# A four-layer graph network on one core: the hops of the second nucleus step from two exact float32r parts, with the widened adjacency kept in DRAM

## The chip, the cores and the metric

The kernel runs on one core of a Trainium2 chip. The metric is the device time of one execution in microseconds (us), here the median of three. The engines are TensorE (PE in the rows, with its weight loads as PEld), VectorE (DVE), ScalarE (ACT), GpSimd (POOL) and SyncE (SP), which only issues DMAs.

## The reference, cut to what matters

Four layers work on `x` [2048, 512] and a 0/1 adjacency [2048, 2048]. Each adds its result to its input and normalises the rows. The third layer takes two steps; in each the rows `Xf` are summed over neighbours ("a hop") and the rows `Xa` are weighted by a sparse softmax (top-p, "a nucleus"). Hops are linear, so the kernel multiplies by `U1s` first and hops later.

```python
S = S + jnp.eye(n); R = S / jnp.clip(S.sum(axis=1, keepdims=True), 1e-12)
for s in range(2):
    A = _adj_from_feats(Xa, W1, W2, W3)      # softmax over the fewest entries that hold 0.9
    Xf = R @ Xf
    Xa = A @ Xa
    Z = Z + (Xf @ U1s[s] + Xa @ U2s[s])
...
output = jnp.matmul(adj, x @ weight) + bias  # the fourth layer
```

## The kernel before

The 2048 rows are cut into 16 tiles of 128. Twelve phases follow each other with a barrier between them; within a phase every engine runs a list written by hand, and semaphores hold the lists together. The transposed adjacency `k.AT` stays in SBUF as fp8 (0 and 1 are exact in it).

**Where full precision is needed, float32 values are split.** Two ways are in use. `sum_and_normalise` (phases `l1` and `l3`) and `normalised_sum` split each value into two float32r parts (`split_exactly`) and multiply them by float32r slots of the adjacency; ScalarE widens a slot of 512 columns of one tile row from `AT` just ahead of use (L977), and a slot is overwritten as soon as TensorE is through with it. Three quarters of the sum go slot by slot (L784), the last one tile by tile with all 16 slots in place (L793). The hops in `second_nucleus_step` use three bf16 parts instead (`k.X3`) with `AT` as fp8 weights.

**The second nucleus step** (L1503 on) runs two things together. The selection: VectorE takes the tiles in eight pairs. For each pair, `select(p)` halves an interval with passes over E (L1958), looks inside it (L1986, L1988), and keeps the weights (`keep`, `settle`, L2018). It starts with L2023; L2029 needs a search that ScalarE made ahead (L1774). In its second halving it finds the largest logit of a later tile (`find_top`, L1949), which TensorE must have made by then, in the middle of `apply` of the pair just settled. GpSimd's `agree(t)` is a partition reduction (L1928) that `settle` waits for.

The hops: 32 of them, 16 for the first hop and 16 for the second. TensorE's `hop(m)` adds the row itself (L1664, an identity times the parts), the neighbours (L1667), and for m < 16 one addend (L1672, m is then the tile). ScalarE copies a hop out to one of three `obuf` (L1806). For m < 16 GpSimd splits it (`split_hop`, L1920 to L1923) and SP stores the parts to DRAM, `hop_parts`; `load_parts` fetches all of them once after hop 15, ahead of hop 16. TensorE's order is: four logits, `HOPS_FIRST` = 10 hops, then for each pair `apply` of its two tiles (L1681, L1688), and `HOPS_AFTER[p]` hops.

SP's list for hop m is `store_hop(m)`: an addend for hop m+2, then a wait for the parts of m, then their store. GpSimd's list has 7 splits, `agree(0)`, `agree(1)`, 3 splits, and so on: `agree` of the next pair always ahead of this pair's splits.

Of the kernel before, what the change touches and what calls it, by code (L numbers as in the profile page):

```python
# [101 lines left out]
class Kept:  # L102


    def __init__(self, nc):
        self.nc = nc
        room = Room(nc, (nc.sbuf_base + 31) // 32 * 32)
        self.AT = room.take("AT", [P, NT, N], F8)
        self.ident = room.take("ident", [P, P], F32)
        self.identb = room.take("identb", [P, P], BF16)  # L110
# [13 lines left out]
        self.X3 = room.take("X3", [P, NT, PARTS, D], BF16)  # L124
# [33 lines left out]
def sum_neighbours(nc, out, AT, parts, i):  # L158

    for j in range(NT):  # L160
        for p in range(PARTS):
            last = nc.tensor.matmul(out, AT[:, j, DS(i * P, P)], parts[:, j, p, :],
                                    start=j == 0 and p == 0, stop=j == NT - 1 and p == PARTS - 1)
    return last


# [19 lines left out]
def prepare_and_score(nc, k, adjT, gat, x, W_seq, a1, a2, s1_rows):  # L186
# [5 lines left out]
    raw = [room.take(f"raw{u}", [P, N], F32) for u in range(RING)]  # L192
    ones = room.take("ones", [P, 1], BF16)
# [39 lines left out]
    with ExitStack() as ctx:  # L233
# [33 lines left out]
        def _(pool):  # L267
            nc.gpsimd.memset(k.ident[:], 0.0).then_inc(ident_made, 1)
            pool.wait_ge(ident_made, 1)
            nc.gpsimd.affine_select(out=k.ident[:], in_=k.ident[:], compare_op=ALU.not_equal, fill=1.0, base=0,  # L270
                                    pattern=[[-1, P]], channel_multiplier=1).then_inc(ident_made, 1)
            pool.wait_ge(ident_made, 2)
            nc.gpsimd.tensor_copy(k.identb[:], k.ident[:])
# [5 lines left out]
        def _(pe):  # L279
# [27 lines left out]
            pe.wait_ge(ident_made, 2)  # L307
# [501 lines left out]
def hop_sums(nc, pe, outs, slots, parts, slot_ready, slot_used, split, summed, kept):  # L809


    for q in range(NQ):
# [5 lines left out]
        for j in range(NT):  # L818
            pe.wait_ge(slot_ready, q * NT + j + 1)
# [6 lines left out]
    pe.wait_ge(slot_ready, NQ * NT)  # L826
# [4 lines left out]
def normalised_sum(nc, k, adj, x1):  # L831
# [26 lines left out]
    with ExitStack() as ctx:  # L858
# [20 lines left out]
        @block.tensor  # L879
        def _(pe):  # L880
            hop_sums(nc, pe, ps, slots, X2, slot_ready, slot_used, split, summed, kept)
# [42 lines left out]
def sum_and_normalise(nc, k, name, base, bias_row, out, keep):  # L924
# [4 lines left out]
    slots = room.take(f"{name}_slots", [P, NT, QW], F32R)  # L929
# [9 lines left out]
    slot_ready = nc.alloc_semaphore(f"{name}_slot_ready")  # L939
    slot_used = nc.alloc_semaphore(f"{name}_slot_used")  # L940
# [7 lines left out]
    with ExitStack() as ctx:  # L948
# [19 lines left out]
        @block.tensor  # L968
        def _(pe):
            hop_sums(nc, pe, ps, slots, X2, slot_ready, slot_used, split, summed, kept)  # L970

        @block.scalar
        def _(act):
            def widen(s):
                q, j = s // NT, s % NT
                slot_free(act, s, slot_used, summed)
                nc.scalar.copy(slots[:, j, :], k.AT[:, j, q * QW:(q + 1) * QW]).then_inc(slot_ready, 1)  # L977

# [6 lines left out]
            for q in range(2, NQ):  # L985
                for j in range(NT):
                    widen(q * NT + j)
                    if j % QT == QT - 1:
                        root((q - 2) * QT + j // QT)
            for t in range(NT - 2 * QT, NT):  # L990
                root(t)

# [28 lines left out]
def logit_factors(nc, k, s, kH, kL, Xa, W1, W2, W3, q_rows, U_out, U_on, out_rows, beta, raised):  # L1021
# [14 lines left out]
    rest = [room.take(f"lf{s}_rest{u}", [P, D], F32) for u in range(SLOTS)]  # L1036
# [22 lines left out]
    on_cast = nc.alloc_semaphore(f"lf{s}_on_cast")  # L1059
    on_kept = nc.alloc_semaphore(f"lf{s}_on_kept")  # L1060
    vec = nc.alloc_semaphore(f"lf{s}_vec")
    with ExitStack() as ctx:
# [80 lines left out]
        def _(act):  # L1143
# [7 lines left out]
            for t in range(NT):  # L1151
# [6 lines left out]
                if s == 0:  # L1158
# [4 lines left out]
                    act.wait_ge(on_summed, t + 1)  # L1163
                    nc.scalar.copy(k.X3[:, t, 0, :], psOn[:]).then_inc(on_cast, 1)
# [7 lines left out]
        def _(dve):  # L1172
# [3 lines left out]
            for t in range(NT):  # L1176
# [8 lines left out]
                if s == 0:  # L1185
# [1097 lines left out]
```

## Time and profile before

| what | us |
|---|---|
| median of 3 runs (2678.54 to 2683.79) | 2680.32 |
| profiled execution, its own time | 2683.34 |
| its span, first to last instruction | 2681.6 |
| phase l1, 924 to 1048 | 124 |
| second nucleus step, 1686 to 2449 | 763 |
| combine_and_support, 2449 to 2555 | 106 |
| phase l3, from 2555 | 126 |

Start times in rows count from the start of the span. The number before a releaser's name, in brackets or behind the bar, is the idle time ahead of an instruction and who ended it. SPq rows are DMA issues.

### The profile page before, as it was taken

How to read it: one execution, taken by the hardware profiler on the slowest of the kernel's cores; microseconds unless marked ns; L12 is line 12 of the kernel's file. 1: busy time of each engine (PE TensorE's matmuls, PEld its weight loads, DVE VectorE, ACT ScalarE, POOL GpSimd, SP SyncE). 2: the span in 40 equal slices, each digit the busy share in tenths (PEclk: the TensorE clock that was granted, in tenths of full speed). 3: DMA queues.
4: the chain of work that ended last, by engine and by line, in shares of the span. 5: the costliest groups of instructions: out<-in, count | busy, mean ns of one | idle time of the engine just before them, and what ended most of it. 6: DMA issues, size and time to landing. Idle time of an engine off the chain costs nothing. (4 is left out here: it accounts for less than half of the span.)

```text
span 2681.6 us, 31711 instructions
## 1 busy us (share of the span) xinstructions
PE 2367.3 (88%) x12496; PEld 1525.6 (57%) x12496; DVE 1689.3 (63%) x2373; ACT 1238.6 (46%) x1671; POOL 342.2 (13%) x249
## 2 busy tenths in 40 slices
PE   8789599999669997996999799899995999995899
PEld 4568599999437785553555355444442444442377
DVE  6830399998474333436556112699999999842845
ACT  5520689997132131222223111556888888410342
POOL 0000033333017200000000000153320000001100
PEclk9889799999889998997999899899997999997999
DMA  8040222220126113220000111111103000004512
GB/s 314 18 195 1 84 85 85 85 85 29 48 80 222 64 44 122 95 77 28 20 19 19 64 55 51 45 62 36 36 20 115 17 18 16 20 16 154 195 41 90
DMA packets 83263, 192.42 MB, mean 72 GB/s; under 512 B 11153, under 2 KB 15249, under 8 KB 78737
## 3 DMA queue, kind: packets, MB, share of 16 engines
q1 hardware_dynamic: 80800, 186.12, 19.6%
q10 hardware_dynamic: 2304, 4.20, 0.4%
q8 instruction: 98, 1.61, 0.2%
q14 instruction: 61, 0.49, 0.1%
HBM read 126.84 MB, written 63.44 MB: 71 GB/s over the span
## 5 line engine op out<-in xcount | busy, mean ns | idle before, releaser
L600 PE MATMUL hd_ps<-hd_V,hd_B 128*128 128x198 bf16 x4096 | 359.6, 249 | 33.4 <-DVE hd_B L556 33.4
L600 PEld LDWEIGHTS hd_ps<-hd_V,hd_B 128*128 128x128 fp8e4 x4096 | 356.2, 98 | 36.8 <-DVE hd_B L556 20.7
L614 ACT ACTIVATE hd_B<-hd_s1b,steep_s 128x2048 fp8e4<-128x2048 f32 x176 | 334.8, 1988 | 31.1 <-PE hd_ps L600 27.8
L1667 PE MATMUL n_banks<-X,AT 128*128 128x512 bf16 x1536 | 337.4, 379 | 0.0
L1688 PE MATMUL n_banks<-X,n_WT 128*128 128x512 f32 x512 | 253.9, 648 | 36.0 <-ACT n_WT L1785 36.0
L1667 PEld LDWEIGHTS n_banks<-X,AT 128*128 128x128 fp8e4 x1536 | 150.5, 98 | 182.4 <-issue 1.9
L573 DVE TENSOR_SCALAR hd_B<-hd_s1b,minus_s 128x2048 fp8e4<-128x2048 f32 x80 | 146.5, 1896 | 142.1 <-DMA hd_s1b<-s_rows 142.1
L1382 PE MATMUL n_banks<-X,n_WT 128*128 128x512 f32 x512 | 229.7, 596 | 7.0 <-ACT n_WT L1421 7.0
L488 PE MATMUL lo_ps<-lo_V,AT 128*128 128x264 bf16 x1536 | 182.7, 281 | 25.1 <-ACT C L480 12.9
L1688 PEld LDWEIGHTS n_banks<-X,n_WT 128*128 128x128 f32 x512 | 102.8, 209 | 154.6 <-issue 133.7
L784 PE MATMUL l_ps<-l_X,l_slots 128*128 128x512 f32 x768 | 177.6, 394 | 6.6 <-DVE l_X L777 6.6
L488 PEld LDWEIGHTS lo_ps<-lo_V,AT 128*128 128x128 fp8e4 x1536 | 149.4, 97 | 58.4 <-ACT C L480 13.2
L977 ACT CAST l_slots<-AT 128x512 fp32r<-128x512 fp8e4 x128 | 76.0, 620 | 199.6 <-PE l_ps L784 103.1
L784 PEld LDWEIGHTS l_ps<-l_X,l_slots 128*128 128x128 f32 x768 | 146.2, 191 | 38.4 <-ACT l_slots L977 7.8
L1382 PEld LDWEIGHTS n_banks<-X,n_WT 128*128 128x128 f32 x512 | 93.8, 191 | 110.3 <-issue 100.0
L556 DVE TENSOR_TENSOR hd_B<-hd_B,AT 128x2560 int32<-128x2560 int32 (+1 forms) x48 | 143.6, 2992 | 20.5 <-ACT hd_B L614 20.5
L1958 DVE SCALAR_TENSOR_TENSOR n_tie<-n_E,n_pairs 128x2048 bf16<-128x2048 f32 x53 | 131.7, 2484 | 1.7
L1958 DVE SCALAR_TENSOR_TENSOR n_rank<-n_E,n_pairs 128x2048 f16<-128x2048 f32 x53 | 128.5, 2424 | 0.0
L85 DVE TENSOR_SCALAR kH<-lf_psK 128x128 fp32r<-128x128 f32 x32 | 9.3, 291 | 183.3 <-PE lf_psK L1134 183.3
L1745 ACT ACTIVATE n_unused<-n_E,n_ones,n_found 128x2048 fp8e4<-128x2048 f32 x56 | 117.3, 2094 | 4.7
L154 PE MATMUL lf_psOn<-lf_u_on,lf_xT 128*128 128x512 f32 x256 | 118.4, 605 | 0.0
L1751 ACT ACTIVATE n_unused<-n_E,n_ones,n_found 128x2048 fp8e4<-128x2048 f32 x56 | 117.2, 2092 | 2.4 <-ACT n_found L1774 0.4
(266 smaller groups left out, 3565.2 us busy)
## 6 DMA issues: line engine op xcount, KB each, us to landing
raw<-in_adjT SPq DMA_DIRECT2D x16, 1024.0 KB, 6.3
hd_s1b<-s_rows SPq DMA_DIRECT2D x16, 1024.0 KB, 6.5
ns_raw<-in_adj SPq DMA_DIRECT2D x64, 256.0 KB, 2.9
values<-lo_V SPq DMA_DIRECT2D x16, 792.0 KB, 11.5
hd_V<-values SPq DMA_DIRECT2D x16, 792.0 KB, 4.4
l_rows<-x SPq DMA_DIRECT2D x32, 256.0 KB, 2.7
hop_parts<-n_parts SPq DMA_DIRECT2D x16, 384.0 KB, 2.5
X<-hop_parts SPq DMA_DIRECT2D x1, 6144.0 KB, 19.7
```

The lines of the kernel that those rows point to most:

```text
L154: last = nc.tensor.matmul(out, xT[:, f, :], w[:, f, :], start=first and f == 0, stop=final and f == FT - 1)
L488: last = nc.tensor.matmul(out[:, c, 0:HC], k.AT[:, j, i * P:(i + 1) * P], V[:, c * HALF:(c + 1) * HALF, j, p, DC:2 * DC], start=j == 0 and ...
L556: return nc.vector.tensor_tensor(bits, bits, k.AT[:, a:b, :].rearrange("p j i -> p (j i)").bitcast(I32), ALU.bitwise_and)
L573: last = nc.vector.tensor_scalar(B[h % 2][:, j, :], s1b[h % 2][:], gat.minus_s2[:, j, h:h + 1], None, ALU.is_ge, saturate=False)
L600: last = nc.tensor.matmul(ps[q][:, i // 2, (i % 2) * PARTS * BOTH:(i % 2 + 1) * PARTS * BOTH], B[h % 2][:, j, (q * QT + i) * P:(q * QT + i ...
L614: last = nc.scalar.activation(B[h % 2][:, j, :], s1b[h % 2][:], ACT.Sigmoid, bias=gat.steep_s2[:, j, h:h + 1], scale=STEEP, saturate=False)
L784: last = nc.tensor.matmul(outs[:, n, :], slot[:, n * P:(n + 1) * P], parts[:, p, :], start=first and p == 0, stop=final and p == HALVES - 1)
L1382: last = nc.tensor.matmul(psA[t % SLOTS], WT[c % 2][:, b, :], k.X[:, j, :], start=j == 0, stop=j == NT - 1)
L1667: last = nc.tensor.matmul(out, k.AT[:, j, node * P:(node + 1) * P], k.X3[:, j, n, :], start=False, stop=m >= NT and j == NT - 1 and n == P ...
L1688: last = nc.tensor.matmul(psO[xa_out(t) % 2], WT[c % 2][:, b, :], k.X[:, j, :], start=j == 0, stop=j == NT - 1)
L1745: ch.add(nc.scalar.activation(unused[:], E[t // PAIR % 2][t % PAIR][:], ACT.Sign, bias=minus_one, scale=scale(t, r), accum_out=col(t, sign ...
L1958: ch.add(nc.vector.scalar_tensor_tensor(out, E[p % 2][a][:], mid[:, a:a + 1], E[p % 2][a][:], ALU.is_ge, ALU.mult, accum_out=above[:, a:a ...
```

## The change

- The hops of the second nucleus step take two float32r parts (`k.X2`) and float32r weights: 2 identity products and 32 of neighbours instead of 3 and 48. GpSimd splits with two operations instead of four. The parts that are stored and loaded again are 512 KB a tile instead of 384 KB.
- The float32r weights come from DRAM. In `l1` ScalarE stores every slot that it widened to a new tensor `wide` (64 stores of 256 KB); `load_columns(m)` fetches the 128 columns of hop m from it, 1 MB in pieces of 512 bytes, into one of two buffers. SP issues it in `store_hop(m - 2)`, ahead of the addend.
- `l3` no longer widens. Its first quarter is loaded in `combine_and_support` (16 DMAs on SP), the others by DMAs on ScalarE's queue when slots come free. The space of `AT` is used for these buffers and for W.
- `HOPS_FIRST` is 13, `HOPS_AFTER` is (3, 0, 3, 3, 3, 3, 3, 1). GpSimd's first group has 9 splits ahead of `agree(0)` and 4 behind `agree(1)`. ScalarE's first copies stand at other places between its search rounds.
- In `logit_factors` 0 VectorE splits straight from PSUM; ScalarE's cast goes.

```diff
-    HOPS_FIRST = 10
-    HOPS_AFTER = (3, 3, 1, 3, 3, 3, 3, 3)
+    HOPS_FIRST = 13
+    HOPS_AFTER = (3, 0, 3, 3, 3, 3, 3, 1)
+    COLUMNS = 2
...
+            def load_columns(m):
+
+                if m >= COLUMNS:
+                    sp.wait_ge(out_summed, m - COLUMNS + 1)
+                i = m % NT
+                sp.dma_start(columns[m % COLUMNS][:].bitcast(F32),
+                             wide[i // QT, :, :, i % QT * P:(i % QT + 1) * P]).then_inc(columns_in[m % COLUMNS], 16)
+
             def store_hop(m):
+                if m + COLUMNS < 2 * NT:
+                    load_columns(m + COLUMNS)
                 if m + 2 < NT:
                     load_addend(m + 2)
                 if m < NT:
                     sp.wait_ge(parts_ready, m + 1)
...
-                for n in range(PARTS):
-                    nc.tensor.matmul(out, k.identb[:], k.X3[:, node, n, :], start=n == 0, stop=False)
+                for n in range(HALVES):
+                    nc.tensor.matmul(out, k.identr[:], k.X2[:, node, n, :], start=n == 0, stop=False)
+                pe.wait_ge(columns_in[m % COLUMNS], 16 * (m // COLUMNS + 1))
                 for j in range(NT):
-                    for n in range(PARTS):
-                        last = nc.tensor.matmul(out, k.AT[:, j, node * P:(node + 1) * P], k.X3[:, j, n, :], start=False,
-                                                stop=m >= NT and j == NT - 1 and n == PARTS - 1)
+                    for n in range(HALVES):
+                        last = nc.tensor.matmul(out, columns[m % COLUMNS][:, j, :], k.X2[:, j, n, :], start=False,
+                                                stop=m >= NT and j == NT - 1 and n == HALVES - 1)
...
                 ch.link(nc.gpsimd.tensor_copy(parts[:, 0, :], rows))
-                ch.link(nc.gpsimd.tensor_tensor(rows, rows, parts[:, 0, :], ALU.subtract))
-                ch.link(nc.gpsimd.tensor_copy(parts[:, 1, :], rows))
-                nc.gpsimd.tensor_tensor(parts[:, 2, :], rows, parts[:, 1, :], ALU.subtract).then_inc(parts_ready, 1)
+                nc.gpsimd.tensor_tensor(parts[:, 1, :], rows, parts[:, 0, :].bitcast(F32),
+                                        ALU.subtract).then_inc(parts_ready, 1)
...
-            for m in range(HOPS_FIRST - 3):
+            for m in range(HOPS_FIRST - 4):
                 split_hop(m)
             agree(0)
             agree(1)
-            for m in range(HOPS_FIRST - 3, HOPS_FIRST):
+            for m in range(HOPS_FIRST - 4, HOPS_FIRST):
                 split_hop(m)
...
             def widen(s):
                 q, j = s // NT, s % NT
                 slot_free(act, s, slot_used, summed)
+                if fetched:
+                    if q:
+                        act.dma_start(slots[:, j, :].bitcast(F32), wide[q, :, j, :]).then_inc(slot_in[j], 16)
+                    return
+                if q:
+                    act.wait_ge(slot_stored[j], 16 * q)
                 nc.scalar.copy(slots[:, j, :], k.AT[:, j, q * QW:(q + 1) * QW]).then_inc(slot_ready, 1)
+                if s:
+                    store_slot(s - 1)
```

TensorE at the first hops of the second nucleus step, before and then now:

```order
710 L1664 MATMUL n1_banks<-X3_58,identb_51 128x512 x3
711 L1667 MATMUL n1_banks<-X3_58,AT_49 128x512 x48
712 L1672 MATMUL n1_banks<-n1_addend0_15943,n1_diagonal_15945 128x512
713 L1664 MATMUL n1_banks<-X3_58,identb_51 128x512 x3
714 L1667 MATMUL n1_banks<-X3_58,AT_49 128x512 x48
```

```order
710 L1698 MATMUL n1_banks<-X2_57,ident_50 128x512 x2
711 L1702 MATMUL n1_banks<-X2_57,n1_columns0_16091 128x512 x32
712 L1707 MATMUL n1_banks<-n1_addend0_16099,n1_diagonal_16101 128x512
713 L1698 MATMUL n1_banks<-X2_57,ident_50 128x512 x2
714 L1702 MATMUL n1_banks<-X2_57,n1_columns1_16092 128x512 x32
```

A hop has 34 products of its parts where it had 51, and it reads a columns buffer instead of `AT`.

SP's queue around hops 8 to 11 of the changed kernel. The L1629 rows are `load_columns`; those shown are for hops 11, 12 and 13. The L1639 rows are the stores of parts 8, 9 and 10:

```order
358 L1639 DMA hop_parts<-n1_parts_16098 128x1024
359 L1629 DMA n1_columns1_16092<-wide 128x16x128
360 L1622 DMA n1_addend1_16100<-x2U 128x512
361 L1639 DMA hop_parts<-n1_parts_16098 128x1024
362 L1629 DMA n1_columns0_16091<-wide 128x16x128
363 L1622 DMA n1_addend0_16099<-x2U 128x512
364 L1639 DMA hop_parts<-n1_parts_16098 128x1024
365 L1629 DMA n1_columns1_16092<-wide 128x16x128
```

The columns of hop 12 (row 362) stand behind the store of part 9 (row 361), which waits for GpSimd's split 9; the list before had only addends in those places.

GpSimd in the changed kernel, the splits around `agree(0)` and `agree(1)` (the x2 row); the CAST of row 188 begins split 9:

```order
183 L1961 CAST n_parts<-n_obuf_16097 128x512
184 L1962 TENSOR_TENSOR n_parts<-n_obuf_16097,n_parts 128x512
185 L1968 ISA
186 L1968 ISA n_bad_all<-n_bad 128x1 x2
187 L71 ISA
188 L1961 CAST n_parts<-n_obuf_16095 128x512
189 L1962 ISA
190 L1962 TENSOR_TENSOR n_parts<-n_obuf_16095,n_parts 128x512
```

Before, the row behind `agree(1)` began split 7 of ten; now it begins split 9 of thirteen.

## Rows read from the trace of the kernel before

**Rows 1.** The second nucleus step in one window: busy time and count by engine, TensorE's clock, DMA share, GB/s.

```profile
1686.00:2449.00 763.00, 684.83 (x2560) 328.06 (x2560) 637.90 (x855) 503.36 (x804) 117.77 (x80) 0.93 0.10 35
```

**Rows 2.** VectorE in order of time: the first instruction of pairs 0, 1, 4, 5, and the last settle.

```profile
1711.57 0.16 DVE L2023 TENSOR_SCALAR n_goal<-n_mass 128x2 f32<-128x2 f32 x1
...
1825.18 0.15 DVE L2023 TENSOR_SCALAR n_goal<-n_mass 128x2 f32<-128x2 f32 x1
...
2070.67 0.15 DVE L2023 TENSOR_SCALAR n_goal<-n_mass 128x2 f32<-128x2 f32 x1
...
2146.61 0.15 DVE L2023 TENSOR_SCALAR n_goal<-n_mass 128x2 f32<-128x2 f32 x1
...
2377.17 0.16 DVE L2018 RECIPROCAL n_rnorm<-n_norm 128x1 f32<-128x1 f32 x1 [0.89 <-DVE n_W L1266]
```

**Rows 3.** Waits in the step: us in total, times, longest.

```profile
DVE n_pairs L2029 <- ACT n_found L1774: 10.4, 3, 5.0
```

**Rows 4.** VectorE in order of time: a late and a just timely `find_top`.

```profile
1841.34 2.29 DVE L1949 TENSOR_REDUCE n_top<-n_banks 128x1 f32<-128x2048 f32 x1 [1.52 <-PE n_banks L1650]
...
2082.33 2.29 DVE L1949 TENSOR_REDUCE n_top<-n_banks 128x1 f32<-128x2048 f32 x1
```

**Rows 5.** TensorE in order of time: two hops' starts, and the last three hops' first and last rows.

```profile
1733.68 0.81 PE L1664 MATMUL n_banks<-X,identb 128*128 128x512 bf16 x3
...
1745.55 0.81 PE L1664 MATMUL n_banks<-X,identb 128*128 128x512 bf16 x3
...
2412.20 0.81 PE L1664 MATMUL n_banks<-X,identb 128*128 128x512 bf16 x3
...
2434.86 10.52 PE L1667 MATMUL n_banks<-X,AT 128*128 128x512 bf16 x48
```

**Rows 6.** The chain that ended last, in phase l3.

```profile
2556.72 88.92 PE l_ps L784 x384
2645.66 0.63 ACT l_slots L977
...
2646.43 29.29 PE l_ps L793 x128
```

**Rows 7.** GpSimd in order of time: two operations of a split.

```profile
1785.76 0.61 POOL L1920 CAST n_parts<-n_obuf 128x512 bf16<-128x512 f32 x1 [2.74 <-DMA hop_parts<-n_parts]
1786.45 1.16 POOL L1921 TENSOR_TENSOR n_obuf<-n_obuf,n_parts 128x512 f32<-128x512 f32 x1
```

**Rows 8.** VectorE's passes over E (L1958): ns of the shortest, median and longest.

```profile
L1958 DVE SCALAR_TENSOR_TENSOR n_tie<-n_E,n_pairs x53: 2340/2351/3271, 1712.0 to 2334.3; 128x2048 bf16<-128x2048 f32 x53
```

**Rows 9.** DMA queue, 1685 to 1690, the first qT loads: packets, MB, share of 16 engines.

```profile
q1 hardware_dynamic: 288, 0.13, 10.0%
```

**Rows 10.** DMA, whole span: the queue, and two kinds of issue with median us to landing.

```profile
q1 hardware_dynamic: 80800, 186.12, 19.6%
...
ns_raw<-in_adj SPq DMA_DIRECT2D x64, 256.0 KB, 2.9
...
n_qT<-q_rows SPq DMA_DIRECT2D x32, 64.0 KB, 1.9
```

**Rows 11.** GpSimd from `agree(1)` on, in order of time.

```profile
1817.83 1.24 POOL L1928 PARTITION_ALL_REDUCE n_bad_all<-n_bad  x1 [5.49 <-DVE n_bad L2009]
1818.95 2.77 POOL L1920 CAST n_parts<-n_obuf 128x512 bf16<-128x512 f32 x1
1828.81 2.87 POOL L1921 TENSOR_TENSOR n_obuf<-n_obuf,n_parts 128x512 f32<-128x512 f32 x1 [7.08 <-issue]
```

**Rows 12.** SP in order of time: the store behind that split.

```profile
1833.63 0.32 SPq L1609 DMA_DIRECT2D hop_parts<-n_parts  x1
```

**Rows 13.** TensorE in order of time: `apply` of pair 0, then of pair 3 and that pair's first hop.

```profile
1830.46 1.04 PE L1681 MATMUL n_banks<-ident,n_W 128*128 128x128 f32 x8
...
2069.91 1.97 PE L1681 MATMUL n_banks<-ident,n_W 128*128 128x128 f32 x8 [17.61 <-DVE n_rnorm L2018]
...
2114.48 0.82 PE L1664 MATMUL n_banks<-X,identb 128*128 128x512 bf16 x3
```

More of the change, by code:

```diff
@@ L154, in project_tile @@
         last = nc.tensor.matmul(out, xT[:, f, :], w[:, f, :], start=first and f == 0, stop=final and f == FT - 1)
-    return last
[L158 to L163, printed above, removed]
     return last
@@ L806, in slot_free, with hop_sums @@
             eng.wait_ge(summed, (q + 1) * QT)
-def hop_sums(nc, pe, outs, slots, parts, slot_ready, slot_used, split, summed, kept):
+def hop_sums(nc, pe, outs, slots, parts, slot_there, slot_used, split, summed, kept):
     for q in range(NQ):
@@ L825, in hop_sums @@
         last.then_inc(summed, QT)
-    pe.wait_ge(slot_ready, NQ * NT)
+    for j in range(NT):
+        slot_there(NQ - 1, j)
     for n in range(QT):
@@ L880, in _, with slot_there @@
         def _(pe):
-            hop_sums(nc, pe, ps, slots, X2, slot_ready, slot_used, split, summed, kept)
+            def slot_there(q, j):
+                pe.wait_ge(slot_ready, q * NT + j + 1)
+            hop_sums(nc, pe, ps, slots, X2, slot_there, slot_used, split, summed, kept)
         @block.scalar
@@ L921, in _, with sum_and_normalise @@
                 dve.wait_ge(kept, t + 1)
-def sum_and_normalise(nc, k, name, base, bias_row, out, keep):
+def sum_and_normalise(nc, k, name, base, bias_row, out, keep, wide):
     RING = 4
@@ L928, in sum_and_normalise @@
     X2 = room.take(f"{name}_X2", [P, NT, HALVES, D], F32R)
-    slots = room.take(f"{name}_slots", [P, NT, QW], F32R)
+    fetched = not keep
+    slots = k.fetched if fetched else room.take(f"{name}_slots", [P, NT, QW], F32R)
     rows = [room.take(f"{name}_rows{u}", [P, D], F32) for u in range(RING)]
@@ L939, in sum_and_normalise @@
     slot_ready = nc.alloc_semaphore(f"{name}_slot_ready")
+    slot_stored = [nc.alloc_semaphore(f"{name}_slot_stored{j}") for j in range(0 if fetched else NT)]
+    slot_in = [nc.alloc_semaphore(f"{name}_slot_in{j}") for j in range(NT if fetched else 0)]
     slot_used = nc.alloc_semaphore(f"{name}_slot_used")
@@ L969, in _, with slot_there @@
         def _(pe):
-            hop_sums(nc, pe, ps, slots, X2, slot_ready, slot_used, split, summed, kept)
+            def slot_there(q, j):
+                if not fetched:
+                    pe.wait_ge(slot_ready, q * NT + j + 1)
+                elif q:
+                    pe.wait_ge(slot_in[j], 16 * q)
+            hop_sums(nc, pe, ps, slots, X2, slot_there, slot_used, split, summed, kept)
         @block.scalar
@@ L989, in _ @@
                         root((q - 2) * QT + j // QT)
+            if not fetched:
+                store_slot(NQ * NT - 1)
             for t in range(NT - 2 * QT, NT):
                 root(t)
+            if not fetched:
+                for j in range(NT):
+                    act.wait_ge(slot_stored[j], 16 * NQ)
         @block.vector
@@ L1306, in first_nucleus_step @@
     E = [room.take(f"n0_E{u}", [P, N], F32) for u in range(EBUFS)]
-    W = [room.take(f"n0_W{u}", [P, N], F32) for u in range(SLOTS)]
+    spare = Room(nc, k.AT_at)
+    W = [spare.take(f"n0_W{u}", [P, N], F32) for u in range(SLOTS)]
     others = room.take("n0_others", [P, N], F32)
@@ L1554, in second_nucleus_step @@
     hop_in = nc.alloc_semaphore("n1_hop_in")
+    columns_in = [nc.alloc_semaphore(f"n1_columns_in{u}") for u in range(COLUMNS)]
     addend_in = [nc.alloc_semaphore(f"n1_addend_in{u}") for u in range(2)]
```

84 lines of the change are left out of this document (49 added, 35 removed).

## The prediction

> **What bounds the kernel now.** I read the windows by stage first. In the second nucleus step TensorE is busy for 684.8 of 763 us and VectorE for 637.9 [rows 1], so the shares alone would name TensorE. The order of time says otherwise. From the first pair at 1711.57 to the last settle at 2377.17, VectorE hardly stops: its waits for others are 10.4 us for ScalarE's search and 1.5 us for a logit that TensorE made late [rows 2 to 4]. TensorE waits at the end too, and works alone only behind the last settle. So the step is a VectorE chain of 666 us with a TensorE tail, and a cheaper hop shortens the tail and those few waits. In phase l3 TensorE is the chain that ended last, without gaps but one at the last quarter [rows 6].
>
> **What a hop costs.** Before, a hop with addend takes 1745.55 - 1733.68 = 11.87 us, and the last three take 2434.86 + 10.52 - 2412.20 = 33.2, 11.06 each, or 0.217 a product of 51 [rows 5]. The changed product is the one of l3: float32r parts, float32r weights, 88.92 / 384 = 0.2316 us [rows 6], weight loads included. 34 of them are 7.87 us, with the addend (11.87 - 11.06 = 0.8) 8.7. So 32 hops give back some 101 us of TensorE, nearly all of it under VectorE's chain.
>
> **The tail.** Behind the last pair stand 3 hops before and 1 now, whose columns were loaded long ahead: 33.2 - 7.9 = **-25.3**.
>
> **GpSimd's splits slow VectorE.** VectorE's passes take 2.35 us, and up to 3.27 beside GpSimd [rows 8]. Pair 4, with no split beside it, takes 2146.61 - 2070.67 = 75.94; pairs 1 to 3 take 2070.67 - 1825.18 = 245.49 with 9 splits [rows 2]. Less three times 75.94 and the 1.5 wait, 16.1 are left, 1.8 a split. A split was 2 x (0.61 + 1.16) = 3.54 us of GpSimd at least and is now one of each, 1.77 [rows 7]; I halve the price to 0.9. Bounds: 0.6 (the copy turns out free) to 1.8 (only the subtraction that stays costs anything). 16 splits: -14.4, between -19 and 0. By the Trainium skill (SBUF — State Buffer, Who interferes with whom) a VectorE instruction with two SBUF inputs and a GpSimd one that reads SBUF exclude each other, and the second blocks fully. The longest pass agrees: 0.92 us more than the median. By that rule the splits could cost up to 3.54 and 1.77, and the saving would be up to 28 us and the whole sum about -39.
>
> **The columns in time.** 128 + 128 + 32 packets took 10.0% of 16 engines over 5 us, 28 ns each [rows 9]. A hop's columns are 2048 pieces, 128 an engine: 3.6 us, and some 1.6 fixed, from the 1.9 of a load with 8 an engine [rows 10]: **5.2 us**. The far bound is the mean packet of the whole queue, 0.196 x 16 x 2681.6 / 80800 = 104 ns, that is 15 us. With two buffers the load for hop m+2 starts when hop m ends, and has a hop of 8.7 us to land. At 5.2 it is hidden; the third hop of a pair likewise.
>
> **Where it isn't hidden: hop 12.** SP's queue is in order. The columns of hop 12 stand behind the store of part 9, and split 9 stands on GpSimd behind `agree(1)`, which waits for VectorE's last row check of pair 0. In the trace `agree(1)` starts at 1817.83, 7.35 before pair 1 starts at 1825.18 [rows 2, 11], and the first split behind it is long: its second operation follows after a 7.08 us gap and ends at 1831.68, 13.85 after `agree(1)` began [rows 11]; SP's store follows at 1833.63, after the other two operations [rows 12]. Now: pair 0 loses seven splits at 1.8 and gets nine at 0.9, so pair 1 is due at 1825.2 - 4.5 = 1820.7, `agree(1)` at 1813.3, split 9 is through at 1827.2, and the columns of hop 12 are issued at 1828 behind the 512 KB of part 9 and land at about 1834.5. The first hop started at 1733.68 - 2 x 11.87 = 1710 [rows 5], so hop 11 is done at 1710 + 2.2 for logits + 12 x 8.7 = 1817. Hop 12 runs from 1834.5, at first at the lower clock, to 1845.8, and only then `apply` begins, where it began at 1830.46 [rows 13]. The logit VectorE needs comes 1841.34 - 1830.46 = 10.9 later, at 1856.7. VectorE wants it 1841.34 - 1.52 - 1825.18 = 14.6 after the pair's start, 1 less for lighter splits: 1834.3. It waits 22.4 instead of 1.5: **+20.9**. Queued behind that wait are VectorE's whole list, and with it all that follows. Bounds: 0 (the columns come some other way in time) to 32 (the load takes 15).
>
> **The sum of VectorE's chain.** Pair 0: -4.5. Pair 1: the wait +20.9, and lighter splits, some hidden in it, -3.6. Pair 2 has three splits still: -2.7. Pair 3 has none: -5.4. The 10.4 us of waits for the search hang on hop copies: before, a pair's first hop starts 2114.48 - 2069.91 = 44.6 behind `apply`; each hop ends 3.2 to 6.3 us earlier now, so the first two waits (5.4) go, and of the third, 5.0, I take 3. Together **-3.7**. From pair 4 on TensorE needs 44.6 + 3 x 7.9 = 68 of 76 us. The 8.4 MB load of parts falls in pair 2, whose TensorE list has no hop in it.
>
> **Phase l3: +4.** Before, TensorE waits for a last slot 2646.43 - 2645.64 = 0.8 us at the last quarter [rows 6]. Now that slot comes by a DMA issued when the third quarter is summed; such a load lands in 2.9 [rows 10], +2.1, and restarting behind a gap of 3 us costs about 2 more (the eight transposes behind a gap took 1.97 instead of 1.04, and that clock lasts longer than they [rows 13]). Bounds +2 to +6.
>
> **At nothing:** the 64 stores in l1 (ScalarE has 1.2 us free in each 1.8 us slot, an issue takes 0.32 [rows 12]; uncovered it would be 64 x 0.3 = 19 us), the 16 loads in combine (VectorE has every tile's data some us early; uncovered 16 x 0.7 = 11), the lighter split in `logit_factors` (TensorE sets its pace), one copy ahead of the first transposes.
>
> Total -25.3 - 3.7 + 4 = **-25**. The profiled execution took 2683.34, so 2658.3 on it; it lay 3.0 above the median of 2680.32, so I give **2655**.
>
> **Rivals.**
> 1. *Hop 12's columns are not late* (GpSimd gets the split in ahead of `agree`, or VectorE's need comes later). For it: the list gives split 9 its data at about 1800, when `agree(0)` may still be waiting. Against it: the list is fixed, and GpSimd sat before `agree` for most of its time. Then -46, 2634.
> 2. *The columns' load is the bound, and it is slower than before.* If a 512-byte piece costs 130 ns, the load takes 18 us, hops go at (18 + 8.7) / 2 = 13.4, hop 12 ends 34 us later than forecast, and the later pairs' third hops come 10 us late with 8 to spare, 5 x 2.3 more: -25 + 34 + 12 = +21, 2701. It decides from a load of about 16 us on. The 28 ns row speaks against it; that row has only 8 pieces an engine in flight.
> 3. *TensorE, now idle in every pair, runs each `apply` at the lower clock, and the logits are late each time.* Behind the 17.61 us gap 8 transposes took 1.97 instead of 1.04 [rows 13], and still VectorE found the logit just made [rows 4]. If each of five pairs loses 3.4 more, +17, 2672. By the Trainium skill (TensorE: Matmul & The Clock Gate, Part 1) the throttled clock is the default and activity releases it, which would bring this about wherever the gaps are new.
> 4. *Something else hides the saving*: same, 2680.
>
> **How the numbers follow.** Forecast 0.50 (its own range 2643 to 2666), rival 1 0.22, rival 2 0.09, rival 3 0.10, rival 4 0.05, larger gains by lighter splits (2620 to 2630) 0.04. The range 2628 to 2674 holds the forecast, rival 1 and rival 3. No change is within 0.2%, 5 us, which is about what a measurement can tell. Faster 0.86, same 0.05, slower 0.09.
>
> **What would show it.** Right: one TensorE gap of some 18 us ahead of hop 12 that ends with the DMA of columns; one VectorE wait of about 22 us at L1949 in pair 1 and else next to none; hops of 7.9 and 8.7 us; one hop behind the last settle, 2412.2 - 2377.2 + 7.9 = 43 us from it to the step's last product; passes over E of 3.2 us about half as often; a gap of 3 us or so ahead of l3's last quarter. Wrong: landing times of columns over 9 us, gaps ahead of many hops, or l1's slots arriving late behind ScalarE's issues.

## The result, and the profile after

| | before | changed |
|---|---|---|
| median | 2679.99 us (8 runs, 2677.6 to 2683.8) | 2672.82 us (8 runs, 2670.5 to 2676.9) |
| span of the profiled execution | 2681.6 us | 2674.3 us |

The ratio is 0.9974, 95% interval 0.9964 to 0.9984: 7.2 us faster, where 25 were forecast. The sign was right, the size was not.

The change between the two profiles, cut at the same instructions as the prediction's sum. Waits first, those of VectorE in the step (us in total, times, longest):

```profile
DVE n_top L1989 <- PE n_banks L1684: 30.2, 4, 21.5
DVE n_pairs L2069 <- ACT n_found L1809: 11.8, 5, 2.9
```

The second row is the one that [rows 3] showed with 10.4 us. It was to shrink to 2 and has grown. The first holds the one long wait that was forecast, 21.5 us; of its other 8.7 us, 8.5 stand ahead of pair 0. VectorE in order of time, the starts of pairs 0, 1 and 4, the late `find_top` of pair 1, and the last settle (to lay beside [rows 2, 4]):

```profile
1713.15 0.16 DVE L2063 TENSOR_SCALAR n_goal<-n_mass 128x2 f32<-128x2 f32 x1
...
1823.21 0.15 DVE L2063 TENSOR_SCALAR n_goal<-n_mass 128x2 f32<-128x2 f32 x1
...
1858.39 2.29 DVE L1989 TENSOR_REDUCE n_top<-n_banks 128x1 f32<-128x2048 f32 x1 [21.53 <-PE n_banks L1684]
...
2079.36 0.15 DVE L2063 TENSOR_SCALAR n_goal<-n_mass 128x2 f32<-128x2 f32 x1
...
2386.28 0.16 DVE L2058 RECIPROCAL n_rnorm<-n_norm 128x1 f32<-128x1 f32 x1 [0.91 <-DVE n_W L1281]
```

TensorE in order of time: the last hop of the step, and the first product of l3 (to lay beside [rows 5, 6]):

```profile
2420.84 7.63 PE L1702 MATMUL n_banks<-X,n_columns 128*128 128x512 f32 x32
...
2542.70 91.41 PE L777 MATMUL l_ps<-l_X,fetched 128*128 128x512 f32 x384 [2.81 <-DVE l_X L770]
```

| stretch | before | changed | difference | forecast |
|---|---|---|---|---|
| up to pair 0 | 1711.57 | 1713.15 | +1.6 | 0 |
| pair 0 | 113.61 | 110.06 | -3.6 | -4.5 |
| pair 1 | 82.81 | 99.48 | +16.7 | +17.3 |
| pair 2 | 81.34 | 81.14 | -0.2 | -2.7 |
| pair 3 | 81.34 | 75.53 | -5.8 | -5.4 |
| pair 4 to the last settle | 306.50 | 306.92 | +0.4 | -8.4 |
| last settle to the last product | 68.21 | 42.19 | -26.0 | -25.3 |
| from there to l3's first product | 111.34 | 114.23 | +2.9 | 0 |
| l3 to the end | 124.9 | 131.6 | +6.7 | +4 |
| sum | | | -7.3 | -25 |

The sum is that of the two spans. The first line is chance: in the other profiles of this study, which change nothing ahead of pair 0 in most cases, it starts between 1709.3 and 1714.9.

The long wait was forecast with its chain, and this is how it reads. GpSimd, then SP, then TensorE, each in order of time:

```profile
1816.18 1.25 POOL L1968 PARTITION_ALL_REDUCE n_bad_all<-n_bad  x1 [0.38 <-DVE n_bad L2049]
1817.30 2.77 POOL L1961 CAST n_parts<-n_obuf 128x512 fp32r<-128x512 f32 x1
1827.18 2.64 POOL L1962 TENSOR_TENSOR n_parts<-n_obuf,n_parts 128x512 fp32r<-128x512 f32 x1 [7.11 <-issue]
```

```profile
1829.85 0.32 SPq L1639 DMA_DIRECT2D hop_parts<-n_parts  x1
1830.21 0.53 SPq L1629 DMA_DIRECT2D n_columns<-wide  x1
```

```profile
1827.33 1.03 PE L1698 MATMUL n_banks<-X,ident 128*128 128x512 f32 x2
1837.12 9.51 PE L1702 MATMUL n_banks<-X,n_columns 128*128 128x512 f32 x32 [8.77 <-DMA n_columns<-wide]
1846.47 1.02 PE L1707 MATMUL n_banks<-n_addend,n_diagonal 128*128 128x512 f32 x2
1847.33 1.04 PE L1716 MATMUL n_banks<-ident,n_W 128*128 128x128 f32 x8
...
1855.88 0.79 PE L1683 MATMUL n_banks<-kH,n_qT 128*128 128x512 f32 x1
```

`agree(1)`, then split 9 with its 7.11 us gap, then part 9's store, and only behind it the columns of hop 12, which land 7 us later. Hop 12 (9.51 us instead of 7.63, behind the gap) holds up `apply`, and the logit comes 11 us behind it. But hop 11 ends at 1827.3, not at 1817 as forecast. The main reason is a second block of the same kind which the prediction missed, at hop 3: its columns stand on SP behind the store of part 0. SP and TensorE there:

```profile
1738.42 0.32 SPq L1639 DMA_DIRECT2D hop_parts<-n_parts  x1
1738.79 0.53 SPq L1629 DMA_DIRECT2D n_columns<-wide  x1
```

```profile
1745.61 9.22 PE L1702 MATMUL n_banks<-X,n_columns 128*128 128x512 f32 x32 [6.44 <-DMA n_columns<-wide]
```

The wait of 6.4 us and a hop of 9.2 instead of 7.6 us behind it are 8.0 of the 10 us. In the changed kernel they cost nothing of their own, as hop 12 waits for its columns anyway. They matter in the first experiment. No run of this study removes this wait; it is 6.1 to 6.6 us in each of their traces.

### The profile page after: what moved, and what is told of

The parts are those of the page before. It is cut to its first block and busy times, and to the rows that moved or that the text cites. A ratio compares the mean times of both kernels' runs of the same rounds, so it can differ in the third digit from the quotient of the medians.

```text
span 2674.3 us, 30711 instructions
## 1 busy us (share of the span) xinstructions
PE 2284.7 (85%) x11952; PEld 1577.5 (59%) x11952; DVE 1670.6 (62%) x2357; ACT 1194.9 (45%) x1591; POOL 310.3 (12%) x217
## 5 line engine op out<-in xcount | busy, mean ns | idle before, releaser
L1702 PE MATMUL n_banks<-X,n_columns 128*128 128x512 f32 x1024 | 249.1, 401 | 15.2 <-DMA n_columns<-wide 15.2
L1702 PEld LDWEIGHTS n_banks<-X,n_columns 128*128 128x128 f32 x1024 | 195.9, 191 | 64.0 <-DMA n_columns<-wide 16.1
L1998 DVE SCALAR_TENSOR_TENSOR n_tie<-n_E,n_pairs 128x2048 bf16<-128x2048 f32 x53 | 124.6, 2351 | 1.7
L155 PE MATMUL lf_psOut<-lf_u_out,lf_xT 128*128 128x512 f32 x256 | 118.1, 605 | 0.0
L777 PE MATMUL ns_ps<-ns_X,ns_slots 128*128 128x512 f32 x384 | 90.3, 396 | 17.6 <-DVE ns_X L770 17.6
L989 ACT CAST l_slots<-AT 128x512 fp32r<-128x512 fp8e4 x64 | 39.3, 621 | 144.9 <-PEq L2305 94.8
```

What stands on the lines that cost most here:

```text
L155: last = nc.tensor.matmul(out, xT[:, f, :], w[:, f, :], start=first and f == 0, stop=final and f == FT - 1)
L777: last = nc.tensor.matmul(outs[:, n, :], slot[:, n * P:(n + 1) * P], parts[:, p, :], start=first and p == 0, stop=final and p == HALVES - 1)
L1702: last = nc.tensor.matmul(out, columns[m % COLUMNS][:, j, :], k.X2[:, j, n, :], start=False, stop=m >= NT and j == NT - 1 and n == HALVES - 1)
L1998: ch.add(nc.vector.scalar_tensor_tensor(out, E[p % 2][a][:], mid[:, a:a + 1], E[p % 2][a][:], ALU.is_ge, ALU.mult, accum_out=above[:, a:a ...
```

## The experiments

Every kernel was timed in 5 rounds against the kernel before, and each ratio is to that kernel, with its 95% interval. The theories have their names in the expectation ahead of each result. "Agree" is short for GpSimd's `agree(t)`, and a "search wait" is one of VectorE for ScalarE's search. The first four:

**Split 9 ahead of the agrees.** The second loop changes likewise.

```
-            for m in range(HOPS_FIRST - 4):
+            for m in range(HOPS_FIRST - 3):
```

> The changed kernel with split 9 ahead of agree(0) and agree(1) on GpSimd, so that SP stores part 9 and issues the columns of hop 12 some 18 us earlier. In the changed kernel VectorE waits 21.5 us for the logit of pair 1. Theory A (what delays it is hop 12's columns, but hop 12 itself stands ahead of apply as well): hop 11 ends at 1827.3, hop 12 then ends at 1836 instead of 1847.5, the logit comes 10.8 behind it at 1847 and VectorE wants it at 1836.9, so a wait of about 10 stays; the time falls by 11 (9 to 13), to about 2662. Theory B (the columns are the whole delay, as rival 1 of the prediction had it): the wait goes to under 3, the time falls by 18 to 21, to about 2653. Theory C (the wait has another cause): no change, 2673.

2664.12 us, ratio 0.9936 (0.9923 to 0.9949). VectorE's late `find_top` in this kernel:

```profile
1847.74 2.29 DVE L1989 TENSOR_REDUCE n_top<-n_banks 128x1 f32<-128x2048 f32 x1 [10.47 <-PE n_banks L1684]
```

Theory A: the wait falls to 10.5, not to nothing, and the time by 8.7, just under the forecast 9 to 13. With the columns in time, TensorE passes from hop 11 to hop 12 without a gap and ends it at 1836.7, 12 us behind the start of pair 1. So 11 of the 21.5 us were for the columns of hop 12. The other 10.5 come from what else stands ahead of `apply`: hop 12 itself with 8.8 us, and the 8.0 us lost at hop 3, either of which could take most of them away. Some 3 of the 11 come back: pair 0, with ten splits beside it, takes 1.6 us longer, and pair 2 takes 1.6 longer too. (In the profile the pairs from 4 on are 3.2 us shorter besides; the median shows nothing of it.)

**Split 8 behind them too**, the opposite dose: `HOPS_FIRST - 5` in both loops.

> The opposite dose: split 8 too stands behind agree(1) on GpSimd. Theory A and B (SP's store of a part stands ahead of the columns of the hop three further on): the columns of hop 11 now land at about 1837 and those of hop 12 behind the next store at 1844; hop 12 ends some 9 later, the wait of pair 1 grows from 21.5 to about 30, the time rises by 9 (7 to 11), to about 2682. Theory C: no change, 2673.

2680.82 us, 0.9997 (0.9988 to 1.0006): 8.0 slower than the changed kernel, and the whole gain is gone.

```profile
1867.42 2.29 DVE L1989 TENSOR_REDUCE n_top<-n_banks 128x1 f32<-128x2048 f32 x1 [32.40 <-PE n_banks L1684]
```

The wait answers to both doses, 10.5, 21.5 and 32.4 us, for one line of GpSimd's list. Theory C is out. The same three kernels also price a split. Eight, nine and ten splits beside pair 0 make it 109.11, 110.06 and 111.67 us long, some 1.3 us a split. (With nine it takes 110.0 to 110.6 in the other traces.) Pair 2 of the changed kernel gives the same price: three splits, and without its search wait of 1.6 us it takes 79.5 where pair 3 without a split takes 75.5.

**Longer hops.** In a pair with three hops TensorE gets 5.6 us more.

```
+                longer = HOPS_FIRST <= m < 2 * NT - 1
                 for j in range(NT):
-                    for n in range(HALVES):
+                    for n in (0, 0, 1) if longer and j % 2 else (0, 1):
```

> Each hop from hop 13 to hop 30 multiplies the first part of every second block twice, 8 products more, about 1.85 us a hop; the sums of these hops are therefore not the reference's. Three hops a pair are 5.6 us more of TensorE, where it now idles 6.6 to 6.9 ahead of each apply. Theory S (in the pairs with three hops ScalarE's own list, 78.7 us with the three hop copies in it, is longer than VectorE's 76, and that is the wait of VectorE for the search): periods of 78.7 and waits of 11.8 us in sum stay as they are, the time moves by less than 2 us. Theory T (the waits hang on when TensorE ends its hops, as the prediction's sum had it: a shorter hop takes them away): a longer hop lengthens them, 1.8 to 5 us a pair, 9 or more in sum.

2668.76 us, 0.9962 (0.9949 to 0.9975): longer hops do not lengthen the waits. They fall from 11.8 to 9.0, and the median by 4. In its profile pair 0 starts 3.3 us earlier, where nothing was changed, and pair 4 is 2.4 shorter, of which more below. Theory T, which was the prediction's own step, forecast 9 us or more of further waits and is refuted. ScalarE's list is what stays. Its last search step at the starts of pairs 4 and 5, first in the kernel before, then in the changed one, then with the longer hops:

```profile
2070.84 0.20 ACT L1774 ACTIVATE n_found<-n_found 128x1 f32<-128x1 f32 x1
...
2149.35 0.20 ACT L1774 ACTIVATE n_found<-n_found 128x1 f32<-128x1 f32 x1
```

```profile
2081.49 0.20 ACT L1809 ACTIVATE n_found<-n_found 128x1 f32<-128x1 f32 x1
2081.60 0.67 ACT L1841 ACTIVATE n_obuf<-n_banks,rscale 128x512 f32<-128x512 f32 x1
...
2160.32 0.20 ACT L1809 ACTIVATE n_found<-n_found 128x1 f32<-128x1 f32 x1
```

```profile
2075.47 0.20 ACT L1810 ACTIVATE n_found<-n_found 128x1 f32<-128x1 f32 x1
...
2154.33 0.20 ACT L1810 ACTIVATE n_found<-n_found 128x1 f32<-128x1 f32 x1
```

78.5, 78.8 and 78.9 us, for hops of 11.06, 7.93 and 9.8 us. VectorE's own list is 76. In each of them ScalarE reads a hop's sum the moment it comes to the copy: no wait stands in front of the row at 2081.60. Its list isn't free of TensorE, though. Of the 78.8 us ScalarE waits 7.6 for the transposes and products of `apply`, much as in the kernel before (7.9 of 78.5), and none for a hop.

**Short hop copies.** ScalarE writes one column of a hop's sum.

```
-                nc.scalar.activation(obuf[o % OBUFS][:], psO[o % 2], ACT.Copy,
+                wide_of = 1 if HOPS_FIRST <= m < first_hop[NP - 2] else D
+                nc.scalar.activation(obuf[o % OBUFS][:, :wide_of], psO[o % 2][:, :wide_of], ACT.Copy,
```

> ScalarE's copy of a hop's sum from PSUM writes one column of 512 for the hops 13 to 27 (the other columns of these rows are left out, so the result is not the reference's); everything else stays, the semaphore too. A copy is then about 0.2 instead of 0.67 us, a pair with three of them 1.2 to 1.4 shorter on ScalarE. Theory S (ScalarE's list is the bound of these pairs): the waits for the search fall from 11.8 to about 6, the pairs with three hops take 77.3 instead of 78.7, the time falls by 4 to 6. Theory T (TensorE's hops or its clock set them): no change in the waits, under 1 us in the time.

2664.56 us, 0.9946 (0.9933 to 0.9958), 8.3 less than the changed kernel. Waits of VectorE in it:

```profile
DVE n_pairs L2070 <- ACT n_found L1809: 2.7, 3, 1.2
```

Theory S holds, and by more than forecast: 2.7 us are left, not 6. Pairs 4 and 5 take 76.1 and 75.8. ScalarE is now ahead and waits for VectorE instead (5.3 us, 3.7 of them ahead of pair 3, where it waited 0.7 before). So the waits for the search hang on ScalarE's work, in which each copy is 0.67 us, and not on when TensorE ends a hop. Not all of the gain is the copies', as TensorE also ran faster here in some pairs: the first eight products of `apply` took 5.60, 5.24 and 5.25 us in the pairs 3, 4 and 6, against 6.66, 6.35 and 6.12 in the changed kernel. Pair 5 tells the two apart. There they took 6.57 against 6.19, slower if anything, and still VectorE waits 0.8 us for the next search instead of 2.6.

**What TensorE's clock adds to that list.** ScalarE copies what TensorE transposes, so a slow `apply` is in its list as well. Behind much the same idle time at the start of pair 3, TensorE ran thus in the changed kernel and then with the longer hops:

```profile
2003.07 1.97 PE L1716 MATMUL n_banks<-ident,n_W 128*128 128x128 f32 x8 [26.08 <-DVE n_rnorm L2058]
2005.72 6.66 PE L1723 MATMUL n_banks<-X,n_WT 128*128 128x512 f32 x8 [0.69 <-ACT n_WT L1820]
```

```profile
2000.31 1.97 PE L1717 MATMUL n_banks<-ident,n_W 128*128 128x128 f32 x8 [25.23 <-DVE n_rnorm L2059]
2002.96 5.06 PE L1724 MATMUL n_banks<-X,n_WT 128*128 128x512 f32 x8 [0.69 <-ACT n_WT L1821]
```

The same eight products took 6.66 and 5.06 us. The windows of the first 10 us, granted clock third from the end, in the same order:

```profile
2003.00:2013.00 10.00, 9.24 (x20) 4.93 (x21) 8.98 (x18) 9.26 (x15) 0.00 (x0) 0.56 0.00 1
```

```profile
2000.30:2010.30 10.00, 9.30 (x29) 5.79 (x30) 9.03 (x17) 9.25 (x15) 0.00 (x0) 0.73 0.00 1
```

Of 2.4 GHz the shares 0.56 and 0.73 were granted, so the higher level came back sooner in the second. Behind gaps of 26.0 us five further traces have 5.13, 5.60, 6.65, 6.68 and 6.71 us. ScalarE's list of that pair is 79.1 us in the first and 75.9 in the second (2003.05 to 2082.17, 2000.28 to 2076.15). That chance, and no edit, explains the 2.4 us by which pair 4 is shorter in the third experiment and in the seventh below. It can be as much as the whole search wait: in the trace of all three edits (below), with every copy at its full 0.67 us, the eight products took 5.97 and 5.15 us in the pairs 4 and 5, and both pairs take 75.8 us without a search wait. By the Trainium skill (TensorE: Matmul & The Clock Gate, Part 1) a throttled clock is the default and activity has to release it. The trace agrees as far as the first row of each goes, 1.97 us against the 1.04 of eight transposes without a gap.

**Twelve hops ahead.** On the kernel of the first experiment.

```
-    HOPS_FIRST = 13
-    HOPS_AFTER = (3, 0, 3, 3, 3, 3, 3, 1)
+    HOPS_FIRST = 12
+    HOPS_AFTER = (3, 1, 3, 3, 3, 3, 3, 1)
```

> Split 9's place in the list as in the run before (three splits behind the two agrees), and in the tables 12 hops ahead of the pairs, not 13, and one hop in pair 1, where there was none: HOPS_AFTER = (3, 1, 3, 3, 3, 3, 3, 1). Split 9 ahead of the agrees left a wait of 10.5 us in pair 1 at 2664.1 us. Theory A (what is left is hop 12's own time, 8.8 us, ahead of apply): hop 11 ends at about 1827, the logit comes some 10.8 later, VectorE waits 1 to 3 us; 8 less than with 13 hops, about 2656. Theory D (TensorE would be late anyway, since hop 3 and the clock cost it 8 us, and the hop in pair 1 adds to ScalarE's list): the wait stays over 6 us or comes back in the pair behind; 2660 to 2664.

2650.86 us, 0.9898 (0.9882 to 0.9913). Theory A again, with 5 us more than forecast (13 less than the first experiment, where 8 were expected). Pair 1's `find_top`:

```profile
1837.52 2.29 DVE L1989 TENSOR_REDUCE n_top<-n_banks 128x1 f32<-128x2048 f32 x1 [1.83 <-PE n_banks L1684]
```

Both parts of the 21.5 us are now removed, and pair 1 takes 80.5 us where it took 99.5. Between the two profiles lie 14.3 us. Besides the 8.6 of this wait they are 3.0 less of search waits (8.1 instead of 11.1), 1.3 in pair 0 with nine splits beside it again, and a start 1.4 earlier, by chance.

**The last hop into pair 6**, HOPS_AFTER = (3, 0, 3, 3, 3, 3, 4, 0) on the changed kernel.

> The changed kernel with the last hop moved from behind the last settle into pair 6, HOPS_AFTER = (3, 0, 3, 3, 3, 3, 4, 0). There TensorE idles 11.9 us ahead of the last apply and ScalarE has no search left. The prediction's tail term (each hop behind the last settle costs its whole 7.9 us): the time falls by 7.9 (7 to 9), to about 2665. Rival (the end of the step is set by SP's stores, or the moved hop holds apply up): 0 to 4 less.

2665.70 us, 0.9948 (0.9934 to 0.9961), -7.1. A hop behind the last settle does cost nearly its whole 7.9 us, and one ahead of it, where TensorE idled 11.9 us, nothing.

**l3 with two sets of slots.** The loads of a quarter wait for the quarter before the last.

```
-    slots = k.fetched if fetched else room.take(f"{name}_slots", [P, NT, QW], F32R)
+    slots = room.take(f"{name}_slots", [P, NT, QW], F32R)
+    if fetched:
+        slots = [k.fetched, slots]
...
-                slot_free(act, s, slot_used, summed)
                 if fetched:
                     if q:
-                        act.dma_start(slots[:, j, :].bitcast(F32), wide[q, :, j, :]).then_inc(slot_in[j], 16)
+                        slot_free(act, s - NT, slot_used, summed)
+                        act.dma_start(slots[q % 2][:, j, :].bitcast(F32),
+                                      wide[q, :, j, :]).then_inc(slot_in[q % 2 * NT + j], 16)
```

> In l3 the fetched slots have two sets, so a quarter's columns load while the quarter before the last is still multiplied, and the last quarter finds all its slots. In the changed kernel TensorE waits 2.77 us there and starts again at the lower clock, and a product of the first three quarters takes 91.4 / 384 = 0.238 us where it took 0.2316. Theory W (wait and restart cost what stands in the rows): the wait and about 1.5 to 2 us of the last quarter go, -4 to -5, about 2668. Theory X (the traffic itself slows the products, 2.5 us in three quarters and more in the fourth): the wait goes but products of 0.238 stay in all four quarters, -3 to -4. Rival: the loads now crowd at the start of l3 and hold up its first rows: 0 to +3.

2665.78 us, 0.9951 (0.9938 to 0.9965), -7.0. TensorE in l3, a row a quarter:

```profile
2539.32 30.13 PE L777 MATMUL l_ps<-l_X,fetched 128*128 128x512 f32 x128 [2.81 <-DVE l_X L770]
2569.28 29.22 PE L777 MATMUL l_ps<-l_X,l_slots 128*128 128x512 f32 x128
2598.34 30.02 PE L777 MATMUL l_ps<-l_X,fetched 128*128 128x512 f32 x128
2628.21 29.20 PE L786 MATMUL l_ps<-l_X,l_slots 128*128 128x512 f32 x128
```

The wait is gone. The two quarters that read their weights from the place of the adjacency (`fetched`) take 0.9 us longer than the two that read them from the place l1 uses. All four are loaded by the same traffic, which speaks against theory X. The -7.0 is more than the forecast 4 to 5. The wait, its restart and two quarters from the upper place are worth 2.8 + 1.4 + 1.7 = 5.9 us. In the profile the first 5 us of l3 were granted 1.00 of 2.4 GHz and held 22 products, where the changed kernel's were granted 0.66 and held 15, behind the same wait of 2.81 us; and pair 4 is the 2.4 us shorter that were told above. Both are chance.

**l3 without loads.** `act.dma_start(...)` becomes `pass`, and TensorE's waits for it go.

> l3 leaves out the 48 loads of the quarters 1 to 3 and TensorE's waits for them and multiplies the slots of quarter 0 again, so the output's later rows are not the reference's. Theory X (4 MB written into SBUF a quarter slow TensorE's products): the first three quarters are back at 88.9 us and the last at 29.3, no wait; -6.5 (5.5 to 7) against the changed kernel, about 2666. Theory Y (the longer product of l3 comes from where the slots lie, or is chance from run to run): the 2.8 wait and its restart go, 91.4 stays, -4.5.

2668.54 us, 0.9957 (0.9944 to 0.9971), -4.3.

```profile
2542.67 91.42 PE L777 MATMUL l_ps<-l_X,fetched 128*128 128x512 f32 x384 [2.81 <-DVE l_X L770]
2633.93 30.03 PE L786 MATMUL l_ps<-l_X,fetched 128*128 128x512 f32 x128
```

Theory Y. With no load in l3 at all, the first three quarters still take 91.4 us and the last 30.0. It is the place, not the traffic.

**32 bytes up.** Both places were compared by their remainder modulo 64 bytes: `fetched` begins at 16512, a multiple of 64, l1's slots and X2 32 past one.

```
         room = Room(nc, (nc.sbuf_base + 31) // 32 * 32)
+        room.at += 32
         self.AT_at = room.at
```

The same line stands ahead of X, so that all above it moves by 64.

> The changed kernel with the whole region in which the adjacency, the columns and the fetched slots lie moved up by 32 bytes a partition (from 16512 to 16544), and X and all above it by 64. The fetched slots then begin 32 bytes past a multiple of 64, as the slots of l1 and the slots of the second set do and as X2 does. Measured so far: 128 products of l3 take 30.0 to 30.1 us from the fetched slots and 29.2 from the second set, with and without loads beside them. Theory P (the place modulo 64 bytes, alone or against that of X2, makes the difference): fetched quarters fall to 29.2, a hop's 32 products from 7.63 to 7.4, l3 is 3 to 3.5 shorter, the time 3 to 4, to about 2669. Theory Q (it is the region, not the alignment): 30.1 and 7.63 stay, no change of the time.

2669.49 us, 0.9957 (0.9944 to 0.9971). The last quarter takes 29.99, a hop's products 7.60. Theory Q: this alignment is not the cause. Why products with weights from the lower place are 3% slower stays open. The median is 3.3 below the changed kernel's, the size that theory P forecast, but with overlapping intervals, and the rows that theory P names have not moved. In the profile l3 is 1.8 shorter, 1.4 of it by a quicker restart in the last quarter, and the pairs are the same to 0.4 us.

**All three edits together**: the first and fifth experiments' lists, HOPS_AFTER = (3, 1, 3, 3, 3, 3, 4, 0), and two sets.

> Three edits together: twelve hops ahead with one in pair 1 and three splits behind the agrees (2650.9 alone), the last hop in pair 6, HOPS_AFTER = (3, 1, 3, 3, 3, 3, 4, 0) (-7.1 alone on the changed kernel), and l3's slots in two sets (-7.0 alone there, of which 2.3 in VectorE's periods by a TensorE clock that came back sooner, so 4.7 in l3). If they add, which they should since they act at different places, 2650.9 - 7.1 - 4.7 = 2639 (2635 to 2643). Against it: pair 6 holds four hops and its apply begins when TensorE has just ended them; then 3 to 5 more.

2639.94 us, 0.9845 (0.9831 to 0.9858). They add: 2639 was forecast. With the shift on top:

> The kernel of the three edits with the shift by 32 and 64 bytes as well. Theory P: the two quarters from the fetched slots are 0.9 shorter each and hop 11 ends 12 x 0.2 = 2.4 us earlier, which takes up to 1 from the wait of pair 1: 2 to 3 less than without the shift, about 2636. Theory Q: the same time as without it.

2637.68 us, 0.9844 (0.9830 to 0.9857), the same, as by theory Q.

**Quarter 0 loaded in l3**, on the kernel of the three edits; the 16 loads in combine are gone.

> The kernel of the three edits (2639.9; from the step's last product, 2399.7, to l3's first 115.0 us) with the 16 loads of quarter 0 taken out of combine and issued by ScalarE at the start of l3, where TensorE now waits for them. Theory L (the 4.2 MB in combine slow its rows; the stage is 2.9 longer in the changed kernel, 114.2 against 111.3): the stage in front of l3 becomes 2.5 to 3 shorter, and l3 starts 0 to 2 later behind its own first load; 0 to 3 less, about 2638. Theory M (it is something else, the lower clock of TensorE or the order at the end of the step): the stage keeps its length, and with the first load not hidden the time rises by 0 to 3.

2641.42 us, 0.9852 (0.9835 to 0.9868): no gain. From its first row to its last normalised one VectorE needs 81.9 us in combine before, 86.0 in the changed kernel, 84.8 with the three edits and 82.7 here. VectorE's last multiply-add of a tile, before, changed, and in this kernel (busy us, then mean ns of one):

```profile
L2147 DVE SCALAR_TENSOR_TENSOR cs_y<-cs_y,cs_rstd,cs_x 128x512 f32<-128x512 f32 x16 | 13.1, 820 | 0.6
```

```profile
L2191 DVE SCALAR_TENSOR_TENSOR cs_y<-cs_y,cs_rstd,cs_x 128x512 f32<-128x512 f32 x16 | 14.7, 918 | 0.6
```

```profile
L2194 DVE SCALAR_TENSOR_TENSOR cs_y<-cs_y,cs_rstd,cs_x 128x512 f32<-128x512 f32 x16 | 12.0, 752 | 0.6
```

This row alone proves nothing, since it takes 12.0 us too in two traces with all the loads (32 bytes up, with and without the three edits). Together with the multiply-add ahead of it, it takes 28.7 us before and 29.2 here, and 29.3 to 32.3 in the twelve traces with the loads. VectorE's whole span there is 82.7 to 86.6 us, and one of the twelve, that of the longer hops, has the same 82.7 as this kernel. So the traces point to longer passes of VectorE beside the loads, some 2 of the 2.9 us, but one trace without the loads doesn't show it. Taken out of combine, they are missed at l3's start:

```profile
2513.99 31.80 PE L777 MATMUL l_ps<-l_X,fetched 128*128 128x512 f32 x128 [7.39 <-DMA fetched<-wide]
```

## Why the prediction was wrong

**The tail: right.** -25.3 forecast, -26.0 measured. Moving one more hop (-7.1) confirms the price of a hop there.

**Hop 12's late columns: right in mechanism and size**, 20.9 against a wait of 21.53 instead of 1.52. Its inner working had a fault that stayed hidden: hop 3 was late as well, so hop 11 ended at 1827.3 and not at 1817. The sum did not move, since the columns land at 1837 either way. But the prediction's rival 1, "hop 12's columns are not late", would have brought half of what it said, as the first experiment shows; the other half hangs on hop 3 and hop 12 themselves.

**The columns' load: nearly.** 5.2 us forecast; the median from issue to landing is 6.0. Rival 2 had its threshold at 16 us and fell with that.

**The splits: 0.9 us was too little for one.** It is 1.3. At that price and the prediction's 1.8 for an old split, pair 0 would have gained 7 x 1.8 - 9 x 1.3 = 0.9 us. It gained 3.6 of the forecast 4.5, so an old split cost more there too, some 2.2 us (an estimate from these rows): two errors of size that partly cancel. VectorE's passes over E, shortest, median and longest:

```profile
L1998 DVE SCALAR_TENSOR_TENSOR n_rank<-n_E,n_pairs x53: 2346/2348/3368, 1715.8 to 2345.6; 128x2048 f16<-128x2048 f32 x53
```

By the Trainium skill (SBUF — State Buffer, Who interferes with whom) a VectorE instruction with two SBUF inputs contends with a GpSimd one that reads SBUF, and their shared port pair is an exclusive lock. The trace agrees as far as the longest pass goes, 1.0 us over the median. If all of a split blocked VectorE, it would cost 0.61 + 1.29 = 1.9 us; measured were 1.3. Which VectorE work a split runs beside for nothing, no run shows.

**The failed step: "the 10.4 us of waits for the search hang on hop copies [...] each hop ends 3.2 to 6.3 us earlier now, so the first two waits (5.4) go".** It read a releaser's name (ScalarE) and went on to the engine that feeds it, without asking whether ScalarE had waited for a hop. It had not. ScalarE's list of a pair with three copies takes 78.5 to 78.9 us in the three traces laid side by side, for hops of 11.06, 7.93 and 9.8 us, and VectorE's takes 76. In these traces ScalarE's list is shorter only with shorter copies or where TensorE's clock came back sooner in `apply`. From pair 4 on the forecast was -8.4 and the trace shows +0.4. Two of the three waits stayed (2.66 and 2.63 us for 2.63 and 2.75), the third fell from 5.05 to 2.87 where 3 had been taken off it, and a fourth of 2.01 us is new: pair 4 starts behind three copies now, where there was one. All this is 8.8 of the 17.8 us by which 2655 missed. Pair 2's missing 2.5 us is in part of the same kind, since 1.6 of it is a search wait that stands there now.

**l3: +6.7 instead of +4.** The longer wait was sized well (+2.0 of a forecast 2.1), the restart too (31.4 - 30.0 = 1.4 of 2). What was not foreseen is that each quarter from the lower place costs some 0.8 more, 3.2 in all (91.4 against 88.9 us for three, 30.0 against 29.3 for the last). Its cause is open.

**"At nothing": doubtful for combine.** The stage with its 16 loads takes 2.9 us more. The loads may cost some 2 of them; that isn't shown. The other edits of that list show no cost.

The rest: pair 0's start (+1.6) is chance, and the tail gave 0.7 more. Rival 3 named the time, 2672, but not the way there: the logits were late once in the pairs, not each time. The clock does matter, by way of ScalarE's list. That 2672.8 lies inside the range of 2628 to 2674 is therefore luck: the upper end was put there for rival 3, and the forecast's own range ended at 2666.

## What to carry to other kernels

When a wait's releaser is an engine, go back along that engine's own rows ahead of the release. If no idle time stands in front of the rows that read the work you make cheaper, making that work cheaper gives nothing there; what counts is the engine's own work and the idle time that it does have. A queue in order turns one late item into a late load for a hop three further on; before moving work behind a synchronising step, list for every queue what stands behind it. Work that is hidden costs nothing until it is the last: a hop moved from behind the last settle into an idle stretch gave 7.1 of its 7.9 us, while shorter hops under VectorE's chain gave nothing from pair 4 to the last settle (+0.4 us).

## What the runs showed of the hardware

- Float32r products with weights at bytes 16512 to 49279 of a partition take 30.0 us per 128, with or without DMA traffic beside them and whether or not they are moved up by 32 bytes. With weights from byte 148448 on they take 29.2. The cause is open.
- Behind gaps of 25 to 26 us the same eight products took between 5.06 and 6.71 us in different executions. The moment at which TensorE's higher clock comes back varies from one execution to the next, and a pair's length with it by 2.4 us. At l3's start, behind 2.81 us, the first 5 us were granted 0.66 in one execution and 1.00 in another.
- Eight to ten GpSimd splits beside VectorE's passes cost 1.3 us each in pair 0, and three of them as much each in pair 2.
